# Graph layer and routed experts: the last node group cut to one tile, routing's weights and first rows loaded in the first stage

**Profiler page.** How to read it: one execution, slowest core, us unless ns; L and a number is a source line. 1 busy time by engine, 2 the same in 40 slices (tenths; PEclk the granted TensorE clock), 3 DMA queues, 4 the chain that set the end, 5 groups by cost and what they waited for, 6 DMA issues and landing times. The chain is left out here.

```text
span 1308.9 us, 19342 instructions
## 1 busy us (share of the span) xinstructions
PE 1142.1 (87%) x7143; PEld 776.1 (59%) x7143; DVE 800.9 (61%) x1434; ACT 660.1 (50%) x806; POOL 194.7 (15%) x185
## 2 busy tenths in 40 slices
PE   5894768888889999999993999999995499999995
PEld 3562345555656666666662455555553488888885
DVE  5975999999888788787664243434324723333331
ACT  3562999888878777777640444444532011111110
POOL 3556010000000000000000000000000054444421
PEclk9996999999999999999995999999997789999998
DMA  7123598677665355444425364644323085455510
GB/s 256 65 89 101 148 288 208 190 188 150 154 130 119 90 128 114 106 97 91 87 41 165 129 211 176 221 167 159 130 105 120 7 335 187 176 185 162 188 71 14
DMA packets 255113, 188.08 MB, mean 144 GB/s; under 512 B 154147, under 2 KB 238372, under 8 KB 254896
## 3 DMA queue, kind: packets, MB, share of 16 engines
q1 hardware_dynamic: 191600, 100.36, 28.5%
q0 software_dynamic: 11984, 46.72, 10.7%
q10 hardware_dynamic: 51440, 39.79, 9.3%
HBM read 65.61 MB, written 85.20 MB: 115 GB/s over the span
## 5 line engine op out<-in xcount | busy, mean ns | idle before, releaser
L751 ACT CAST counts<-win_ps 128x980 f16<-128x980 f32 (+1 forms) x311 | 294.5, 979 | 77.8 <-PE win_ps L832 75.0
L832 PE MATMUL win_ps<-col_hot,src_hot 128*128 128x245 f16 x1258 | 193.7, 278 | 37.3 <-ACT counts L751 25.6
L1515 PE MATMUL down<-wd,HT 128*128 x896 | 203.5, 381 | 0.0
L1354 PE MATMUL r_up<-r_xT,w 128*128 128x512 f32 x416 | 197.2, 599 | 0.0
L649 DVE TENSOR_TENSOR col_hot<-cols,codes 128x1960 f16<-128x1960 f16 x164 | 192.2, 1172 | 0.0
L1515 PEld LDWEIGHTS down<-wd,HT 128*128 128x128 f32 x896 | 166.8, 191 | 20.6
L832 PEld LDWEIGHTS win_ps<-col_hot,src_hot 128*128 128x128 f16 x1258 | 114.0, 99 | 104.7 <-issue 28.3
L843 PE MATMUL dst_ps<-counts,v1p 128*128 128x384 f16 (+1 forms) x914 | 175.4, 314 | 0.6 <-DVE counts L664 0.6
L1492 ACT COPY HT<-e_tps 128x512 f32<-128x512 f32 x56 | 32.8, 585 | 255.1 <-PE e_tps L1503 255.1
L765 ACT COPY turned_back<-win_ps 128x1536 f16<-128x1536 f16 (+3 forms) x108 | 137.7, 1275 | 44.8 <-PE win_ps L859 43.1
L883 PE MATMUL src_ps<-turned_back,v1p 128*128 128x512 f16 (+3 forms) x600 | 156.6, 366 | 0.6 <-DVE sumT L673 0.6
(11 more groups left out here) (193 smaller groups left out, 1220.7 us busy)
## 6 DMA issues: line engine op xcount, KB each, us to landing
rows<-r_work SPq DMA_DIRECT2D x26, 1024.0 KB, 4.0
wd<-in_Wd SPq DMA_DIRECT2D x8, 1024.0 KB, 7.3
X<-in_x SPq DMA_DIRECT2D x13, 512.0 KB, 8.0
residual<-X SPq DMA_DIRECT2D x13, 512.0 KB, 2.8
r_work<-residual SPq DMA_DIRECT2D x13, 512.0 KB, 5.3
rows<-r_work SPq DMA_DIRECT2D x13, 512.0 KB, 3.4
kept<-counts ACTq DMA_DIRECT2D x1, 4416.0 KB, 13.7
kept<-counts ACTq DMA_DIRECT2D x1, 4128.0 KB, 14.3
```

Source lines behind the costliest of these rows:

```text
L751: last = nc.scalar.copy(counts[:, band % 2, :, at:at + full * WIN].rearrange("p h (w r) -> p h w r", r=WIN), win_ps[:, n % 2, 0:full, 0:WC ...
L832: last = nc.tensor.matmul(win_ps[:, n % 2, w, 0:WCOL], src_hot[:, b % HOTS, pair, :, half], col_hot[:, b % HOTS, pair, :, half], start=Tru ...
L1354: last = nc.tensor.matmul(up[:, j % 2, :], w1[:, k, j * P:(j + 1) * P], xT[:, k, :], start=(k == 0), stop=(k == K1 - 1))
L1515: last = nc.tensor.matmul(down[:, n % 3, 0:D], HT[:, n % 3, j, :], wd[:, j, ds(e * D, D)], start=(j == 0), stop=(j == KH - 1))
```

**Starting point.**

| what | us |
|---|---|
| median of 3 runs | 1311.65 (1311.12 to 1312.58) |
| the profiled execution | 1311.01, span 1308.9 |
| TensorE matmul busy | 1142.1 (87%) |
| VectorE busy | 800.9 (61%) |
| ScalarE busy | 660.1 (50%) |
| GpSimd busy | 194.7 (15%) |

**Task.**

```python
x = x + gnn(_layernorm(x), edges)          # gnn:
    verts_w0 = verts @ w0_w.T + w0_b       # 256 wide
    verts_w1 = verts @ w1_w.T + w1_b       # 128 wide
    src = concat([edges[:, 1], edges[:, 0]]); dst = concat([edges[:, 0], edges[:, 1]])
    out = verts_w0 + pad(segment_sum(verts_w1[src], dst))
x = x + ffn(_layernorm(x))                 # ffn:
    H = gelu(xf @ W1 + b1)                 # 1024 wide
    probs = softmax(H @ Wg + bg)           # 8 experts
    assign = argmax(probs)
    out = probs[assign] * (H @ Wd[assign] + bd[assign])
```

**Change tried.** The number of tiles follows from the nodes: 49 instead of 52. There are still 13 groups, and the last has one tile; every loop over a group's tiles goes to `in_group(g)`, and operands are cut to its columns. `W1`, `b1`, `Wg` and `bg` are loaded by SyncE in `prepare`, behind the nodes, and the first two groups of the residual are read back there, into a buffer of their own (`X01`). To make room, `graph` has four fetch buffers instead of six, three buffers instead of four for blocks that it turned itself, and one for the diagonal instead of two.

```diff
-TILES = 52
+TILES = -(-NODES // P)
 GT = 4
-GROUPS = TILES // GT
+GROUPS = -(-TILES // GT)
...
-FETCHED = 6
+FETCHED = 4
+BACK = 3
...
+EARLY = 2
...
+def in_group(g):
+    return min(GT, TILES - g * GT)
...
+        first_layer = dict(w1=sb("w1", [P, K1, HID], f32), b1c=sb("b1c", [P, KH], f32), wg=sb("wg", [P, KH, QUAD], f32),
+                           bgr=sb("bgr", [P, EXPERTS], f32))
+        X01 = sb("X01", [P, EARLY, GT, D], f32)
...
+            sp.dma_start(first_layer["w1"][:, :, :], W1.rearrange("(k p) n -> p k n", p=P)).then_inc(later_in, 16)
+            with nc.allow_non_contiguous_dma(reason="a word per hidden feature, once"):
+                sp.dma_start(first_layer["b1c"][:, :], b1.rearrange("(k p) -> p k", p=P)).then_inc(later_in, 16)
+            sp.dma_start(first_layer["wg"][:, :, :], Wg.rearrange("(k p) n -> p k n", p=P)).then_inc(later_in, 16)
+            sp.dma_start(first_layer["bgr"][:, :], bg.rearrange("(a n) -> a n", a=1).to_broadcast([P, EXPERTS])).then_inc(later_in, 16)
             for g in range(GROUPS):
                 sp.wait_ge(res_ok, g + 1)
                 sp.dma_start(res_t[:, tiles(g), :], X[:, tiles(g), :]).then_inc(res_out, 16)
+                if g == 4:
+                    sp.wait_ge(res_out, 5 * 16)
+                    for early in range(EARLY):
+                        sp.dma_start(X01[:, early, :, :], res_t[:, tiles(early), :]).then_inc(later_in, 16)
             sp.wait_ge(res_out, GROUPS * 16)
+            sp.wait_ge(later_in, 6 * 16)
...
-                pool.wait_ge(y_ok, (g + 1) * HALVES)
-                pool.tensor_tensor(X[:, tiles(g), :], X[:, tiles(g), :], Y[:, g % 2, :, :], ALU.add).then_inc(res_ok, 1)
+                pool.wait_ge(y_ok, halves_to(g))
+                pool.tensor_tensor(X[:, tiles(g), :], X[:, tiles(g), :], Y[:, g % 2, 0:in_group(g), :], ALU.add).then_inc(res_ok, 1)
...
-        back = sb("turned_back", [P, RING, CT, BLOCK, P], f16)
-        diag = sb("diag", [P, 2, CT, BN], f16)
+        back = sb("turned_back", [P, BACK, CT, BLOCK, P], f16)
+        diag = sb("diag", [P, CT, BN], f16)
...
-                        if c >= RING:
-                            act.wait_ge(src_ok, c - RING + 1)
+                        if c >= BACK:
+                            act.wait_ge(src_ok, c - BACK + 1)
...
-                        if band >= 2:
-                            act.wait_ge(diag_added, band - 1)
+                        if band:
+                            act.wait_ge(diag_added, band)
...
+        def x_of(g):
+
+            s = g % X_SLOTS
+            return X01[:, s, :, :] if s < EARLY else X[:, s - EARLY, :, :]
...
-            for g in range(AHEAD):
+            for g in range(EARLY, AHEAD):
                 load(g)
...
-                dve.wait_ge(x_in[g % X_SLOTS], (g // X_SLOTS + 1) * 16)
+                if g >= EARLY:
+                    dve.wait_ge(x_in[g % X_SLOTS], (g // X_SLOTS + (g % X_SLOTS >= EARLY)) * 16)
...
-            for c in range(GT):
-                at = slice(c * GROUPS, (c + 1) * GROUPS)
-                lane_shape, tile_shape = [P, GROUPS, P], [P, GROUPS, SLOT_TILES]
+                at = slice(c * GROUPS, min(TILES, (c + 1) * GROUPS))
+                lane_shape, tile_shape = [P, at.stop - at.start, P], [P, at.stop - at.start, SLOT_TILES]
...
-            act.dma_start(w1[:, :, :], W1.rearrange("(k p) n -> p k n", p=P)).then_inc(w_in, 16)
-            with nc.allow_non_contiguous_dma(reason="a word per hidden feature, once"):
-                act.dma_start(b1c[:, :], b1.rearrange("(k p) -> p k", p=P)).then_inc(w_in, 16)
-            act.dma_start(wg[:, :, :], Wg.rearrange("(k p) n -> p k n", p=P)).then_inc(w_in, 16)
-            act.dma_start(bgr[:, :], row(bg, EXPERTS)).then_inc(w_in, 16)
             act.dma_start(bdr[:, :], row(bd.rearrange("e d -> (e d)"), EXPERTS * D)).then_inc(wd_in, 16)
...
             def hidden(g, j):
+                n = in_group(g) * P
                 if g * KH + j >= 2:
                     pe.wait_ge(h_ok, g * KH + j - 1)
                 for k in range(K1):
-                    last = nc.tensor.matmul(up[:, j % 2, :], w1[:, k, j * P:(j + 1) * P], xT[:, k, :],
+                    last = nc.tensor.matmul(up[:, j % 2, 0:n], w1[:, k, j * P:(j + 1) * P], xT[:, k, 0:n],
                                             start=(k == 0), stop=(k == K1 - 1))
...
-            pe.wait_ge(w_in, 16 * 4)
             pe.wait_ge(fold_ok, 1)
             turn(0)
```

More of the change, by code:

```diff
@@ L216, in build @@
             prepare(nc, allocators, x, w01, b01, residual, v1p, unscale, sumT, ident_f, ident_h,
-                    edge_rows, edges, f32, f16, i32, ALU, ACT, AX, ds)
+                    edge_rows, edges, first_layer, X01, W1, b1, Wg, bg, f32, f16, i32, ALU, ACT, AX, ds)
             graph(nc, allocators, edge_rows, edges, kept, v1p, unscale, sumT, ident_f, ident_h,
                   f32, f16, i32, ALU, ACT, AX, ds)
-        ffn(nc, allocators, residual, sumT, ident_f, W1, b1, Wg, bg, Wd, bd, out,
+        ffn(nc, allocators, residual, sumT, ident_f, first_layer, X01, Wd, bd, out,
             f32, f16, i32, ALU, ACT, AX, ds)
@@ L295, in prepare @@
         unscale_read = sem("unscale_read")
-        x_in, w_in = [sem(f"x_in{g}") for g in range(GROUPS)], sem("w_in")
+        x_in, w_in, later_in = [sem(f"x_in{g}") for g in range(GROUPS)], sem("w_in"), sem("later_in")
         consts, stats_ok, sqrt_ok, scale_ok = sem("consts"), sem("stats_ok"), sem("sqrt_ok"), sem("scale_ok")
@@ L306, in prepare, with tiles, in_half, halves_to @@
         HT = GT // HALVES
-        def tiles(g, half=0, n=GT):
-            return slice(g * GT + half * HT, g * GT + half * HT + n)
+        def tiles(g):
+            return slice(g * GT, g * GT + in_group(g))
+        def in_half(g, half):
+            return min(HT, max(0, in_group(g) - half * HT))
+        def halves_to(g):
+            return sum(in_half(n, half) > 0 for n in range(g + 1) for half in range(HALVES))
         x_t = x.rearrange("(t p) d -> p t d", p=P)
@@ L382, in normalise @@
                 dve.wait_ge(x_in[g], 16)
-                for u in range(GT):
+                for u in range(in_group(g)):
                     own.done(nc.vector.bn_stats(stats[:, u, :], X[:, g * GT + u, :]))
                 own.wait()
-                for u in range(GT):
+                for u in range(in_group(g)):
                     nc.vector.bn_aggr(moments[:, u, :], stats[:, u, :]).then_inc(stats_ok, 1)
@@ L393, in finish @@
             def finish(g, half):
-                at = slice(half * HT, half * HT + HT)
+                n = in_half(g, half)
+                if n == 0:
+                    return
+                at = slice(half * HT, half * HT + n)
                 dve.wait_ge(vps_ok, g * HALVES + half + 1)
@@ L472, in turned_copy @@
                     act.wait_ge(vps_ok, (g - 1) * HALVES)
-                nc.scalar.copy(xT[:, g % 2, :, :], tps[:, :, :]).then_inc(xT_ok, 1)
+                n = in_group(g) * P
+                nc.scalar.copy(xT[:, g % 2, :, 0:n], tps[:, :, 0:n]).then_inc(xT_ok, 1)
             def high_part(g):
-                act.wait_ge(v1_ok, (g + 1) * HALVES)
-                nc.scalar.copy(v1p[:, 0, tiles(g), :], v1[:, g % 2, :, :]).then_inc(hi_ok, 1)
+                act.wait_ge(v1_ok, halves_to(g))
+                nc.scalar.copy(v1p[:, 0, tiles(g), :], v1[:, g % 2, 0:in_group(g), :]).then_inc(hi_ok, 1)
             def centred(g):
@@ L513, in product @@
             def product(g, half):
+                if in_half(g, half) == 0:
+                    return
                 pe.wait_ge(xT_ok, g + 1)
@@ L517, in product @@
                     pe.wait_ge(v1_ok, (g - 1) * HALVES + half + 1)
-                for u in range(half * HT, half * HT + HT):
+                for u in range(half * HT, half * HT + in_half(g, half)):
                     for k in range(2):
@@ L663, in add_diagonal @@
                         v = counts[:, band % 2, band * CT:band * CT + nt, 0:nt * P]
-                        nc.vector.tensor_tensor(v, v, diag[:, band % 2, 0:nt, 0:nt * P], ALU.add).then_inc(diag_added, 1)
+                        nc.vector.tensor_tensor(v, v, diag[:, 0:nt, 0:nt * P], ALU.add).then_inc(diag_added, 1)
                     def sum_sources(c):
@@ L762, in read_block @@
                         act.wait_ge(item_ok, at + 1)
-                        if c >= RING:
-                            act.wait_ge(src_ok, c - RING + 1)
-                        nc.scalar.copy(back[:, c % RING, 0:nt, 0:n, :],
+                        if c >= BACK:
+                            act.wait_ge(src_ok, c - BACK + 1)
+                        nc.scalar.copy(back[:, c % BACK, 0:nt, 0:n, :],
                                        halves(at)[:, 0:CT * BLOCK * P].rearrange("p (k t l) -> p k t l", k=CT, t=BLOCK)[:, 0:nt, 0:n, :]
@@ L771, in read_diagonal @@
                         act.wait_ge(item_ok, at + 1)
-                        if band >= 2:
```

(87 more changed lines are left out.)

16 lines of the change are left out of this document (8 added, 8 removed).

**Effect.** The changed kernel takes 1279.84 us, the median of 4 runs (1279.07 to 1280.89), against 1311.38 us for the kernel before (4 runs beside them, 1311.06 to 1312.58).

What follows compares the result with a forecast made beforehand. No lower bound was named; savings were summed: 7.4 us at routing's start, 15.9 in routing and sorting, 3.5 in the first stage, minus 2 for fewer buffers: 24.8 less, 1286.9, predicted as 1287 us, range 1281 to 1294.

Steps and rivals of the forecast that it cites:

- The eight hidden blocks of the last group: Last routing group: at 128 columns instead of 512, each block saves 0.9 us, 7.2 us in all.
- the pace of the routing's tail: Last group's hidden blocks: turning back between the products was claimed to take 4.08 us for six half tiles.
- The cost of fewer fetch buffers: Graph part, last band: four fetch buffers instead of six make the band end about 2 us later.
- The pace of the transposing loads: Last band: SyncE needs 1.47 us per transposing load while additions come every 1.1 us.
- The first stage: End of first stage: last group's second half disappears and GpSimd's addition shrinks from 2.34 us, 3.5 us less.
- The start of routing: Routing's start: with weights and first rows resident, the first turn moves to about 704.2, 7.4 us less.
- the steps around the last group and its tail: Last group: turning one tile back instead of four saves 4.1 us; logits, folding and turning about 2.2.
- sorting: Sorting with 49 tiles: three fewer matmul pairs, shorter last masks and slightly shorter VectorE steps, 2.4 us less together.
- the rows' wait: Routing's start: residual rows are asked for at 698.30 and first added at 705.41; resident rows allow adding at about 699.6.

**Why the prediction had the direction right and the size too small.**

The kernel became 31.5 us faster because the last of its 13 groups now computes one tile instead of four, which alone took it to 1287.1 us (against 1311.65 in 15 runs of the kernel before), and because routing's weights and first rows are resident when routing starts, the remaining 7.3 us. The forecast named both causes, but reached only 24.8 us and a range that ended at 1281, 1.2 us above the measured 1279.84.

**The eight hidden blocks of the last group were mis-sized: a saving of 0.9 us each was forecast and 1.27 measured.** This is the largest miss that was confirmed by a run, 3.0 of the 6.7 us. The forecast let the turning back between the products go at the pace of the routing's tail, 0.68 us for half a tile. Even so its own figures give more than 0.9: a block of 0.47 us of products and 0.68 of turning is 1.0 shorter than the 2.16 of before. And the pace of the tail does not hold here. In the tail nothing runs between two halves, and TensorE waits for the copies that free its two PSUM buffers (six halves in 4.08 us, behind a wait of 0.24 us for ScalarE's copy). Inside the blocks the products of 128 columns fill that wait: in the trace a block with its half tile lasts 0.88 us, both parts back to back on TensorE (products at 959.89, turning at 960.34, products at 960.77), against 2.16 before, 10.2 us for eight. With nothing but these products widened to 512 columns again the kernel took 1290.61 us, 10.8 more.

**The cost of fewer fetch buffers, 2 us, was not there.** The pace of the transposing loads was read nearly rightly: 1.47 us each was forecast, and the eight loads of the last band started 1.40 us apart on average (670.3 to 680.1) where a single issue took 1.21 us in the median. What failed is the step from that pace to the end of the band. The last load lands about 2.7 us after its issue at 680.1 and the last addition starts at 682.87, only 0.7 us later than before once the 3.29 us by which the band starts earlier are taken off. VectorE's remaining sums wait less for TensorE by then, and the band ends 0.27 us later (687.51 against 690.53); in three more executions with these buffers the last band took 0.46 to 0.67 us more than before. VectorE's waits for a fetched block are 0.73 us in the changed kernel and 1.2 us with only the buffers changed. With only the buffers changed the kernel took 1310.95 us against 1311.65, ratio 0.9993 (0.9984 to 1.0002): no cost that can be measured, and less than 2 us in any case.

**The first stage gave 4.6 us and not 3.5.** The forecast ended the stage with GpSimd's last addition, 3.5 us sooner; it ended 3.56 sooner (104.16 against 107.72). That match is partly luck, as TensorE was 0.45 us later in this execution already when it turned the second group's rows; counted from there the addition ended 4.0 us sooner. What was left out is the store behind it: it shrinks from 512 KB to 128 KB and lands in 1.7 us instead of 2.8, and SyncE waits for it 1.3 us instead of 2.4 before the next part can start. The Trainium skill, in "DMA: Bandwidth & Descriptors", section "Anatomy of one DMA — SWDGE (gpsimd) path", fits 2.0 us plus the bytes at 436 GB/s. An estimate by it, for that page's kind of DMA, is 3.2 and 2.3 us; the trace agrees with the difference (1.1 against an estimated 0.9) and is lower in both, so the measured durations decide here.

**The clock was no term of the sum and gave 1.1 us.** Both kernels enter the hidden products at a granted clock of 0.50. Before, it rose 4.5 us after the first product (720.9 against 716.4), after the change 2.6 us behind it (708.5 against 705.9), and the first group's matmuls took 15.19 us instead of 16.31. The two executions with both weights and rows resident show it alike (the group's products last 15.02 and 15.03 us to the next turn), the one with the rows fetched late has it almost not (15.85, against 16.15 with neither). TensorE's idle piece just before the first turn of the rows is 2.9 us in all three with resident weights, so it does not explain the difference; the piece before the second group's sums are turned is 0.8 us with the rows resident and 5.9 without. No run varied this by itself, and why the clock rises sooner stays open.

**The rest held.** The start of routing gave 7.35 us against 7.4 forecast; the steps around the last group and its tail 6.6 against 6.3; sorting 2.3 against 2.4. That the rows' wait had to go beside the weights' was also right: with the weights resident and the rows fetched late the kernel took 1286.06 us, only 1.0 less than with neither, and the runs of the two overlap. That the weights' wait would have stayed with only the rows resident is read from the trace of before (TensorE waits for the last small load until 711.62, the normalised rows are done at 709.97) and was not run. The terms that missed (3.0, 1.7, 1.1 and 1.1 us) all missed to the same side and make 6.9; the measured excess over the sum is 6.7. A range that ended 6 us below the forecast had no room for four misses of one sign.

**One small loss was in no forecast.** The experts' part takes 265.35 to 265.62 us in the three executions with weights loaded early and 263.96 to 264.50 in the three without. All of it arises before the third tile is turned, where TensorE's granted clock rises from 0.50 to 1.00. So about 1 us of what early loading brings to routing (7.35 and 1.1) is lost again there, which fits the 7.3 that the runs show. Its cause was not tested.

**A loss in the trace that is not the fewer buffers'.** The profiled execution of the changed kernel spends 1.9 us more than that of before near 190 us, and it is tempting to put this on the fewer buffers, which act there. The row says otherwise: TensorE was granted 0.50 of its clock between 190 and 193 us. With the fewer buffers alone, and with everything changed but the rows fetched late, the loss is not there: the graph part took 586.96 and 586.85 us from the first gather to the start of routing, against 586.49 before and 587.97 in the changed kernel. In an execution with one tile in the last group and all the old buffers the clock was at 0.53 from 183 to 194 us, and its graph part took 583.3 us to the last band's sum, the longest of all. Yet the same drop at the same place, with the same 1.9 us, came again when only the last group's products were widened. So it may belong to the changed kernel by another way than its buffers; that is not shown. The Trainium skill, in "TensorE: Matmul & The Clock Gate", section "A second HAM failure mode: psum-queue depth-cycling", tells of such swings between the two levels in a kernel whose TensorE is idle for short times between groups of matmuls. The trace here fits that picture (TensorE waits 0.2 to 1.1 us between groups just before the drop) and does not prove it; why one execution has the drop here and another elsewhere stays open. The median of the changed kernel is 1.05 us below its profiled execution.

**What to carry to other kernels.**

A padded last group costs its full pace wherever groups are processed one after the other: count the time by the group's period in each stage, not by the share of padding. When a part of interleaved work shrinks, do not price the other part at the pace that it has alone, since its waits are filled; take the two busy times, and the pace alone only as a bound. When a supplier is slower than its consumer over a short stretch, follow its last piece to the landing and see what the consumer waits for afterwards; the difference of the two paces times the pieces is not yet the loss. A wait at a stage's start goes away only if every load that ends near the last one is moved too.

**What the runs showed of the hardware.**

The last store before the barrier at the end of the first stage is on the path with its landing time, 2.8 us for 512 KB and 1.7 us for 128 KB: SyncE waited 2.4 and 1.3 us for it. SyncE was held 1.19 to 1.21 us by most transposing loads of the last band, and started them 1.3 us apart. TensorE's granted clock fell to half inside the graph part in every profiled execution, at differing places: for about 3.5 us from 144 us in the kernel before, for as long near 190 us in the changed kernel (1.9 us lost), and for 11 us with a granted mean of 0.53 in an execution with the old buffers. The same eight products near 20 us took 2.84 to 4.14 us from one execution to another, although the granted clock is shown as 1.00 there; what slowed them stays open. Two profiled executions should be aligned at one repeating instruction per band before a difference of a few microseconds is given to the change.
